# A transformer block on one core: attention results divided inside attention, expert weights loaded there, and the output projection in fp32r parts

## The diff under test

- `attend`: in the second and later bodies GpSimd loads the sums of the body before, VectorE inverts them, and GpSimd stores them, multiplies the results by them in four pieces of 512 tokens and stores these. GpSimd loads the weights `w13` after it has cleared the lists.
- `mix`: no division but for the last body's rows (GpSimd). Results and `wo` are split in a high part (ScalarE) and a low part (VectorE) in fp32r, one pair of tiles ahead, and each projection is high x high + high x low + low x high. ScalarE does the scaling of the layer norm.
- `last_lists` takes over the list writes that `mix` had not done, loads the list on GpSimd's queue and gathers the tokens of the first four expert tiles.
- `finish_tokens`: `total` is added by an accumulating DMA into four buffers; the last store goes out in four parts.
- Two routing tiles are bfloat16; several tiles take other places in memory.

```diff
+    NSUM = 2 * REP * T // P
+    SUM_AT, INVERT_AT, STORE_AT, DIVIDE_AT = 2, 4, 5, 6
+    identf, v_all, w2, w13 = keep["identf"], keep["v_all"], keep["w2"], keep["w13"]
...
+                    if not first:
+                        normalize(n - 1, r)
+
+            def normalize(m, r):
+
+                b, gp = m // (NKV // 2), m % (NKV // 2)
+                body_sums = sums_of(d, m, T)
+                if r == SUM_AT:
+                    for i in range(2):
+                        pool.wait_ge(out_stored[i], (m + 1) * (U // 2) * NSTORE * 16)
+                        pool.nop(nofuse=True)
+                    pool.dma_start(sums[:, :], body_sums).then_inc(sums_loaded, 16)
+                if r == STORE_AT:
+                    pool.wait_ge(sums_inverted, m + 1)
+                    pool.nop(nofuse=True)
+                    pool.dma_start(body_sums, sums[:, :]).then_inc(inverses_stored, 16)
+                    pool.wait_ge(inverses_stored, (m + 1) * 16)
+                    pool.nop(nofuse=True)
+                if r == DIVIDE_AT:
+                    for c in range(NCH):
+                        q = m * NCH + c
+                        tokens = bass.ds((b * NCH + c) * CH, CH)
+                        rows = d["attnT"][bass.ds(gp * P, P), tokens]
+                        pool.dma_start(raw[:, :], rows).then_inc(raw_loaded, 16)
+                        src = d["sums"][bass.ds(gp * 2 * REP, 2 * REP), tokens].unsqueeze(1).broadcast_to([2 * REP, HD, CH])
+                        pool.dma_start(inv[:, :], src).then_inc(raw_loaded, 16)
+                        pool.wait_ge(raw_loaded, (q + 1) * 32)
+                        nc.gpsimd.tensor_tensor(raw[:, :], raw[:, :], inv[:, :], ALU.mult).then_inc(divided, 1)
+                        pool.wait_ge(divided, q + 1)
+                        pool.nop(nofuse=True)
+                        pool.dma_start(rows, raw[:, :]).then_inc(quotients_stored, 16)
+                        pool.wait_ge(quotients_stored, (q + 1) * 16)
+                        pool.nop(nofuse=True)
 
...
             clear_lists(nc, pool, d, B * NS, zero, vacant, filled, cleared)
+            for which, (name, shared) in enumerate((("w1T", "sw1T"), ("w3T", "sw3T"))):
+                pool.dma_start(w13[:, which, :, 0:E * INTER], d[name]).then_inc(w13_loaded, 16)
+                pool.dma_start(w13[:, which, :, E * INTER:WIDTH], d[shared]).then_inc(w13_loaded, 16)
+            pool.wait_ge(w13_loaded, 64)
...
+                    if r == INVERT_AT and not first:
+                        dve.wait_ge(sums_loaded, n * 16)
+                        nc.vector.reciprocal(sums[:, :], sums[:, :]).then_inc(sums_inverted, 1)
...
+    PAIR, UNITS = 2 * P, NT // 2
+    RAW_FROM = UNITS - T // PAIR
...
-            sp.dma_start(sums[:, :], flat_sums).then_inc(sums_loaded, 16)
-            sp.wait_ge(sums_inverted, 1)
-            sp.dma_start(flat_sums, sums[:, :]).then_inc(inverses_stored, 16)
-            sp.wait_ge(inverses_stored, 16)
-
-            def load_raw(chunk, i):
-                tokens = slice(chunk * CH, (chunk + 1) * CH)
-                sp.dma_start(attnT[i][:, :, :], d["attnT"].rearrange("(k p) t -> p k t", p=P)[:, :, tokens])\
-                    .then_inc(raw_loaded[i], 16)
-                for k in range(KC):
-                    src = d["sums"][k * NKV:(k + 1) * NKV, tokens].unsqueeze(1).broadcast_to([NKV, HD, CH])
-                    sp.dma_start(inv[i][:, k, :], src).then_inc(raw_loaded[i], 16)
-
+            def load_attn(v):
+                tokens = slice(v * PAIR, (v + 1) * PAIR)
+                if v >= 2:
+                    sp.wait_ge(attn_low_ready, (v - 1) * 2)
+                sp.dma_start(raw[v % 2][:, :, :], d["attnT"].rearrange("(k p) t -> p k t", p=P)[:, :, tokens])\
+                    .then_inc(attn_loaded[v % 2], 16)
+                if v == RAW_FROM:
+                    sp.wait_ge(inverses_stored, 16)
+                if v > RAW_FROM:
+                    sp.wait_ge(last_divided, v - RAW_FROM)
+                if v >= RAW_FROM:
+                    src = d["sums"][(KC - 1) * NKV:KC * NKV, tokens].unsqueeze(1).broadcast_to([NKV, HD, PAIR])
+                    sp.dma_start(inv[:, :], src).then_inc(inv_loaded, 16)
+
+            def load_wo(h):
+                sp.dma_start(wo[:, :, :], d["wo"].rearrange("(k p) n -> p k n", p=P)[:, 2 * h:2 * h + 2, :]).then_inc(wo_loaded, 16)
+
+            load_attn(0)
+            load_wo(0)
+            load_attn(1)
+            sp.dma_start(gate[:, :, :], d["gate_wT"].rearrange("(k p) n -> p k n", p=P)).then_inc(gate_loaded, 16)
             for t in range(NT):
-                if t % SUB == 0:
-                    if t >= 2 * SUB:
-                        sp.wait_ge(mixed, t - SUB)
-                    load_raw(t // SUB, t // SUB % 2)
+                if t % 2 == 0 and t and t // 2 + 1 < UNITS:
+                    load_attn(t // 2 + 1)
+                if t >= XR:
+                    sp.wait_ge(summed, t - XR + 1)
+                sp.dma_start(x[t % XR][:, :], d["x"][t * P:(t + 1) * P, :]).then_inc(x_loaded[t % XR], 16)
                 if t == 0:
-                    sp.dma_start(wo[:, :, :], d["wo"].rearrange("(k p) n -> p k n", p=P)).then_inc(wo_loaded, 16)
-                    sp.dma_start(gate[:, :, :], d["gate_wT"].rearrange("(k p) n -> p k n", p=P)).then_inc(wo_loaded, 16)
-                if t >= R:
-                    sp.wait_ge(summed, t - R + 1)
-                sp.dma_start(x[t % R][:, :], d["x"][t * P:(t + 1) * P, :]).then_inc(x_loaded[t % R], 16)
+                    sp.wait_ge(wo_low_ready, 1)
+                    load_wo(1)
+                if t == 2:
+                    sp.dma_start(sums[:, :], body_sums).then_inc(sums_loaded, 16)
+                if t == SUB + 2:
+                    sp.wait_ge(sums_inverted, 1)
+                    sp.dma_start(body_sums, sums[:, :]).then_inc(inverses_stored, 16)
...
-            pe.wait_ge(wo_loaded, 32)
+            pe.wait_ge(gate_loaded, 16)
+            pe.wait_ge(wo_low_ready, 2)
             for front, back, scored, routes in slots():
                 if front is not None:
-                    i, s = front // SUB % 2, front % SUB
+                    i, s = front // 2 % 2, front % 2
                     if s == 0:
-                        pe.wait_ge(attn_ready, front // SUB + 1)
+                        pe.wait_ge(attn_low_ready, (front // 2 + 1) * 2)
                     if front >= 2:
                         pe.wait_ge(summed, front - 1)
                     for k in range(KC):
-                        last = nc.tensor.matmul(ps_w[front % 2][:, :], attnT[i][:, k, s * P:(s + 1) * P], wo[:, k, :],
-                                                start=(k == 0), stop=(k == KC - 1))
+                        for part, of in ((attn_high, wo_high), (attn_high, wo_low), (attn_low, wo_high)):
+                            last = nc.tensor.matmul(ps_w[front % 2][:, :], part[i][:, k, s * P:(s + 1) * P], of[:, k, :],
+                                                    start=(k == 0 and part is attn_high and of is wo_high),
+                                                    stop=(k == KC - 1 and part is attn_low))
                     last.then_inc(mixed, 1)
...
+            def split_high(v, h):
+
+                i = v % 2
+                if h == 0:
+                    act.wait_ge(attn_loaded[i], (v // 2 + 1) * 16)
+                    if v >= 2:
+                        act.wait_ge(mixed, 2 * v - 2)
+                elif v >= RAW_FROM:
+                    act.wait_ge(last_divided, v - RAW_FROM + 1)
+                nc.scalar.copy(attn_high[i][:, 2 * h:2 * h + 2, :], raw[i][:, 2 * h:2 * h + 2, :]).then_inc(attn_high_ready, 1)
+
+            for h in range(2):
+                split_high(0, h)
+                act.wait_ge(wo_loaded, (h + 1) * 16)
+                nc.scalar.copy(wo_high[:, 2 * h:2 * h + 2, :], wo[:, :, :]).then_inc(wo_high_ready, 1)
...
+                    act.wait_ge(shift_ready, u + 1)
+                    if u >= R:
+                        act.wait_ge(x1_turned, u - R + 1)
+                        act.wait_ge(x1_stored[u % R], u // R * 16)
+                    nc.scalar.activation(x1[u % R][:, :], res[u % 2][:, :], ACT.Identity, scale=rstd[u % 2][:, 0:1],
+                                         bias=shift[u % 2][:, 0:1]).then_inc(x1_ready, 1)
+                if front is not None and front // 2 + 1 < UNITS:
+                    split_high(front // 2 + 1, front % 2)
...
-            dve.wait_ge(sums_loaded, 16)
-            nc.vector.reciprocal(sums[:, :], sums[:, :]).then_inc(sums_inverted, 1)
-
-            def divide(chunk):
-                i = chunk % 2
-                dve.wait_ge(raw_loaded[i], (chunk // 2 + 1) * NRAW * 16)
-                nc.vector.tensor_tensor(attnT[i][:, :, :], attnT[i][:, :, :], inv[i][:, :, :], ALU.mult)\
-                    .then_inc(attn_ready, 1)
-
-            divide(0)
+
+            def split_low(v, h):
```

(164 more changed lines are left out.)

77 lines of the change are left out of this document (38 added, 39 removed).

## What the kernel has to compute

```python
q, k, v = (x @ wq), (x @ wk), (x @ wv)          # heads of 16, rope on q and k
weights = softmax(q @ k.T / sqrt(16))
x = layernorm(x + (weights @ v) @ wo)
scores = sqrt(softplus(x @ gate_w.T))
_, idx = top_k(scores + gate_b, 2)
cw = sum of one_hot(idx) * scores[idx]
for e in range(8):
    y = y + (cw[:, e] * silu(x @ w1[e].T) * (x @ w3[e].T)) @ w2[e].T
z = (silu(x @ sw1.T) * (x @ sw3.T)) @ sw2.T
out = layernorm(x + y + z)
```

## Where the time went without the edit

| what | value |
|---|---|
| time, median of 3 runs | 3822.59 us (3803.19 to 3826.92) |
| profiled execution, its own time | 3816.79 us |
| its span | 3815.0 us |
| busy share: TensorE, VectorE, ScalarE, GpSimd | 92%, 82%, 67%, 13% |
| granted clock of TensorE, mean | 0.951 |
| `attend` in the span | about 230 to 2,958 us |
| `mix` | about 2,959 to 3,248 us |
| `last_lists`, then `routed_experts` | 3,253 to 3,300 us, then to about 3,669 us |
| `finish_tokens` | about 3,684 to 3,815 us |
| VectorE in attention, one maximum of 128 x 1,024 | 1,226 ns, 2,088 times |
| reciprocal of the sums, 128 x 1,024 (L1011) | 6.55 us |
| clearing DMAs (L655, L657) | 36 of 256 KB |
| TensorE's wait for the first gathered tokens | 15.8 us |

### One profiled run, no edit

How to read it: one execution, slowest core, us unless ns; L and a number is a source line. 1 busy time by engine, 2 the same in 40 slices (tenths; PEclk the granted TensorE clock), 3 DMA queues, 4 the chain that set the end, 5 groups by cost and what they waited for, 6 DMA issues and landing times. The chain is left out here.

```text
span 3815.0 us, 87439 instructions
## 1 busy us (share of the span) xinstructions
PE 3517.3 (92%) x29416; PEld 1595.4 (42%) x29417; DVE 3142.3 (82%) x3376; ACT 2556.4 (67%) x4817; POOL 510.0 (13%) x554
## 2 busy tenths in 40 slices
PE   8949999999999999999999999999999485699978
PEld 5613333333333333333333333333333243488854
DVE  4558999999999999999999999998999366344447
ACT  2207888888888888888888888887888022244432
POOL 3310023000000000000000000000000026366631
PEclk9958999999999999999999999998999697899989
DMA  4521013100100010010101001000100663366655
GB/s 133 154 56 21 18 42 129 27 21 14 23 18 22 14 27 21 14 23 17 22 14 27 22 14 27 13 22 14 27 22 14 205 208 100 126 119 115 119 133 188
DMA packets 115418, 223.57 MB, mean 59 GB/s; under 512 B 26304, under 2 KB 29568, under 8 KB 111808
## 3 DMA queue, kind: packets, MB, share of 16 engines
q1 hardware_dynamic: 79776, 133.28, 12.8%
q0 software_dynamic: 25504, 61.46, 7.6%
q10 hardware_dynamic: 9696, 23.07, 1.6%
HBM read 130.34 MB, written 86.31 MB: 57 GB/s over the span
## 5 line engine op out<-in xcount | busy, mean ns | idle before, releaser
L597 DVE TENSOR_REDUCE blockmax<-ps_m 128x2 f32<-128x1024 f32 x2088 | 2550.1, 1226 | 151.3 <-PE ps_m L482 129.3
L582 ACT ACTIVATE probs<-ps_s 128x512 f32<-128x512 f32 x4096 | 2225.0, 596 | 472.7 <-PE ps_s L514 411.3
L482 PE MATMUL ps_m<-kT,qT 48*128 48x512 f32 x4176 | 1538.7, 461 | 52.1 <-DMA qT<-scratch_q_parts 33.7
L514 PE MATMUL ps_s<-qT,kT 50*128 50x512 f32 x4096 | 1541.8, 452 | 44.0 <-ACT probs L582 23.7
L528 PE MATMUL ps_o<-probs,vs 128*32 128x256 f32 x16384 | 1312.4, 395 | 0.0
L514 PEld LDWEIGHTS ps_s<-qT,kT 50*128 50x128 f32 x4096 | 630.4, 187 | 901.3 <-ACT probs L582 840.3
L482 PEld LDWEIGHTS ps_m<-kT,qT 48*128 48x128 f32 x4176 | 619.1, 189 | 91.7 <-DVE blockmax L597 56.5
L528 PEld LDWEIGHTS ps_o<-probs,vs 128*32 128x32 f32 x16384 | 331.5, 108 | 748.8 <-issue 375.7
L413 POOL COPY vs<-v_all 128x256 f32 (+1 forms) x64 | 25.6, 401 | 2552.2 <-PE ps_o L528 2541.1
L959 PE MATMUL ps_w<-wo,attnT 128*128 128x512 f32 x256 | 134.1, 674 | 70.9 <-DVE res L1027 37.3
L1489 DVE TENSOR_TENSOR moe_hid<-ps_mu,moe_gated 128x256 f32<-128x256 f32 (+1 forms) x120 | 50.3, 420 | 141.7 <-PE ps_mu L1379 141.7
(11 more groups left out here) (188 smaller groups left out, 2291.4 us busy)
## 6 DMA issues: line engine op xcount, KB each, us to landing
qT<-scratch_q_parts SPq DMA_DIRECT2D x396, 64.0 KB, 2.1
scratch_q_parts<-stage SPq DMA_DIRECT2D x32, 512.0 KB, 6.2
kT<-scratch_k_parts SPq DMA_DIRECT2D x102, 128.0 KB, 4.2
scratch_total<-zero POOLq DMA_DIRECT2D x34, 256.0 KB, 6.8
xt<-in_xT SPq DMA_DIRECT2D x8, 1024.0 KB, 5.3
scratch_attnT<-result SPq DMA_DIRECT2D x256, 32.0 KB
attnT<-scratch_attnT SPq DMA_DIRECT2D x8, 1024.0 KB
inv<-scratch_sums SPq DMA_DIRECT2D x32, 256.0 KB
```

The source lines that it names most:

```text
L482: last = nc.tensor.matmul(ps[:, side, :], qT[r][rows, u * P:(u + 1) * P], kT[kr][rows, kb * CH:(kb + 1) * CH], start=True, stop=True)
L514: nc.tensor.matmul(ps_s[q % RING][:, :], kT[r // NCH % 2][rows, s * P:(s + 1) * P], qT[r % NQ][rows, x // 2 * CH:(x // 2 + 1) * CH], start ...
L582: nc.scalar.activation(probs[s % NR][:, j * CH:(j + 1) * CH], ps_s[q % RING][:, :], ACT.Exp).then_inc(probs_ready, 1)
L597: nc.vector.reduce_max(blockmax[rr % 2][:, :, u, kb], ps[:, :, :], AX.X).then_inc(max_scores_read, 1)
```

## Measured

The kernel now needs 0.99% more time.

The changed kernel is about 1% slower: 3852.89 us (median of 9 runs, 3838.73 to 3867.66) against 3813.67 us of the kernel before in 9 runs, a ratio of 1.0099 with an interval of 1.0075 to 1.0123. The forecast was about 3,740 us. The profiled execution has a span of 3851.4 us against 3815.0 us, 36.4 us more.

| stretch | before | after | difference |
|---|---|---|---|
| start to opening of `mix` | 2958.8 | 2980.5 | +21.7 |
| to the first projection | 28.7 | 14.0 | -14.7 |
| to the last routing matmul of `mix` | 235.0 | 285.3 | **+50.3** |
| to the first matmul of the shared expert | 31.2 | 3.0 | -28.2 |
| to the first transpose of the routed experts | 52.7 | 63.7 | +11.0 |

What follows compares the result with a forecast made beforehand. Four places with separate limits, attention paced by VectorE and routed experts by TensorE: 21 - 13 - 22 - 20 - 25 - 16 - 7 = -82, from 3,822.6 to about 3,740 us, range 3,700 to 3,788.

Steps and rivals of the forecast that it cites:

- the overlap in the mixing stage: Mixing: TensorE's projection, 2.8 us, was to run beside a slot's 5.3 us on ScalarE and VectorE; -20 us.
- 42 us less in all: Mixing: stalls of 37.3 us behind weight loads mostly go (-22), and cheaper projection and slot give -20.
- the slot's chain: Mixing: sqrt, shift, scaling, high part and low part in turn through two engines, some 5.3 us against 6.0.
- the 24 us of the lists: Routing: 41 us less was forecast, -25 from list writes leaving the block's end and -16 from earlier token gathers.
- twelve fp32r matmuls at 2.8 us: Mixing: a projection takes twelve fp32r matmuls at 0.235 us, where eight passes at 524 ns took 4.2 us.
- the idle time of 30.8 us: Routing: the list writes leave the block's end, so most of this time goes, -25 us.
- the wait of 15.8 us: Routed experts: their tokens are gathered before they start, so this wait goes, -16 us.
- Attention: Attention, paced by VectorE: a stall of some 15 us plus 6 us for seven reciprocals, +21 us.
- the wait for the expert weights: Attention, ninth item: GpSimd's 6.3 MB weight load, about 20 us, delays staging the values; a stall of some 15 us.
- GpSimd's divisions: Attention: 40 us for each body, fitting in 81 us; at 100 us, seven bodies each stall by about 18 us.
- The start of mixing: Start of mixing: the wait of 33.6 us for sums, inverses and weights becomes about 20, -13 us.
- the end of the kernel: End: GpSimd's additions become accumulating DMAs and the last store is cut in four, about -7 us.

## Afterwards

### Why the prediction was wrong

**The main cause.** The step that failed is the overlap in the mixing stage. The prediction set the time of a tile to the chain through ScalarE and VectorE, 5.3 us, took TensorE's projection to be hidden beside it, and gave the stage 42 us less in all. The stretch from the stage's first projection to its last routing matmul took 50.3 us more, 285.3 us for 235.0. Call a slot one turn of the stage's loop, in which the engines work on one tile of 128 tokens. The change splits the next pair's results in two halves, one in each slot, at the end of the slot's work on ScalarE and VectorE. TensorE needs both before the pair's even tile. So that tile's projection can't start until the slot before is done up to its split, and VectorE's next slot can't start until the projection is done. For every second tile nothing overlaps: TensorE waited 15 times, 100.9 us in all. In the pair from 3071.70 to 3087.96 us the two slots took 5.45 and 5.39 us, close to the forecast's 5.3, but 5.42 us of projection stood in line with them: 16.3 us for the pair, 8.1 us a tile. With only the order changed, both halves split in the slot of the even tile, the stretch fell to 200.7 us, 34.3 us less than before the change, and the kernel from 1.0099 to 0.9891 of the time before.

**What the prediction did instead.** It added up the slot's chain over ScalarE and VectorE, compared it with TensorE's work as an alternative (the larger of the two counts), and gave no reason why TensorE would run ahead. The first half of a split is done two tiles ahead, but the second only one tile ahead, at the end of that slot, and this dependence made chain and projection a sum for every second tile. With 92 us between the 42 us less and the 50 us more, this step is the largest part of the miss; the next is the 24 us of the lists, below.

**The clock is a consequence.** The prediction took 0.235 us for a matmul, the pace at the full clock. In the changed kernel TensorE idled 6.7 us on average before an even tile (5.48 us in the pair at 3071.70), and most of that tile's twelve matmuls then started 0.43 us apart, at the 1.2 GHz level, before the pace went back to 0.23 us, the 2.4 GHz level. The granted clock of the stretch was 0.75; with the halves split early it rose to 0.87 with the same matmuls. So the projection in line was also the slower one: 5.4 us where twelve matmuls at the full clock take 2.9. The Trainium skill has the two paces for 512 columns in "TensorE: Matmul & The Clock Gate", section "Wait — 56ns, not 53.3ns?": 426.7 ns from start to start while the array is cold. The trace agrees (0.43 us). For the warm array it has 215.7 ns; the fp32r matmuls here started 0.23 us apart, and the measurement decides.

**The products were not the gain.** The prediction had twelve fp32r matmuls at 2.8 us for eight float32 passes (the trace has two for each matmul) at 4.2. The 4.2 was a mean that holds passes at the lower clock; at the full clock the eight take 3.5 us (from 3062.40 to 3065.91 in the kernel before) and the twelve 2.9 us (from 3078.11 to 3080.99 in the changed one). With the projection alone back in float32 (and four buffers for the loaded results in place of two), the kernel took 3744.06 us (ratio 0.9814), and the stretch 179.2 us. The parts save 0.6 us of TensorE's time for a tile at the full clock and put 0.60 us of ScalarE and 0.69 us of VectorE into a slot that these two engines pace. So the rest of the mixing change (earlier divisions, no weight loads in the way, a scaling shared out) is worth 56 us of this stretch (235.0 to 179.2), more than the 42 us forecast, and the split as it is placed takes back 106.

**A second, smaller loss in the same chain.** The shift, an instruction on one column between root and scaling, took 915 ns on average. The first of the stage, with no GpSimd instruction beside it, took 0.16 us:

```profile
3001.63 0.16 DVE L1157 SCALAR_TENSOR_TENSOR shift<-meanvar,rstd 128x1 f32<-128x1 f32 x1
```

The one at 3068.56 ended at 3069.56, with GpSimd's subtraction, which ended at 3069.54. The prediction had the shift in its chain, but not that it is held up. The Trainium skill, "SBUF — State Buffer", section "Who interferes with whom", says that a VectorE instruction with two SBUF inputs contends with a GpSimd instruction that reads SBUF. The shift is such an instruction, and the trace agrees (0.16 us and 1.00 us). With scaling back on VectorE in one instruction, and the shift gone, the stretch lost 31.1 us of 285.3, and with the halves split early as well, 12.9 us of 200.7. These runs take away the shift and ScalarE's scaling together; how much is the hold-up alone isn't shown. It makes the waits longer; it isn't why they exist.

**The lists and the first tokens.** The prediction had 41 us less from the last routing matmul to the first transpose of the routed experts (the idle time of 30.8 us and the wait of 15.8 us). It was 17.2 us less: 28.2 gained at the block's end and 11.0 given back in the next block. The wait moved with the work. GpSimd now begins the block with thirty list writes, 1.27 us from one to the next, from 3283.4 to 3322.6 us, then loads the list and issues the gathers until 3342. TensorE is done with the shared expert's first two chunks at about 3320 and waits 26.8 us for the block's end, which comes behind the gathers. So the step "the tokens are gathered before the routed experts start, so their wait goes" failed too: the gathers are ahead of the block, but TensorE waits for the block. Which of these links would have to be cut to gain more wasn't tried.

**What held.** Attention was forecast 21 us longer and was 21.7, but that is luck, as two errors cancel: the wait for the expert weights cost 19.8 us in the ninth item (60.5 for 40.7 us; 15 forecast), and an item with a reciprocal took 41.2 us for 40.9, so seven of them cost about 2 us and not 6. With that wait alone moved to the end of attention the ratio fell from 1.0099 to 1.0041 and the item to 41.1 us. GpSimd's divisions took at most 46 us for the first body (852.9 to 899.1; 40 forecast) and held up nothing in that item or the next, as forecast. The start of mixing was 14.7 us shorter (13 forecast), the end of the kernel 4.1 us (7 forecast).

### What to carry to other kernels

When work is moved "ahead", find for each consumer the last instruction that it now waits for, and where this stands in its engine's order: a pair that is ready only at the end of the slot before is not ahead at all, and chain and matmuls then add up. Before splitting an operand to make matmuls cheaper, ask which engine paces the stage: here 0.6 us of TensorE's time was bought with 1.3 us of the two engines that set the slot. A wait behind a load in an engine's program holds up all that stands behind it, so put it where the data is needed.

### What the runs showed of the hardware

- fp32r matmuls of 128 x 128 on 512 columns started 0.23 us apart at the full clock and 0.43 us at the lower level; a float32 one stands in the trace as two matmul instructions, 3.68 us for eight in the kernel before, so three fp32r products cost 0.8 of one float32 product (2.9 us for twelve fp32r instructions, 3.5 us for eight float32 ones, each from the first start to the start of the next operation).
- In attention the item at each turn of the loop took 45 to 47.5 us where its neighbours took 40.9, in every kernel. In single executions another item was 5 to 9 us longer (the 25th with 47.1 us in the changed kernel, the 57th with 46.3 us in the one before, the 41st with 50.0 us with both halves split early), so traces of attention can't be compared to better than this.
